# One load for both experts' offsets on TensorE, and a later place for the last turns and ranks of a routed expert layer

## The edit

Four edits.

1. TensorE no longer loads the two offsets of a unit one by one, with a check of bounds, at the head of gate_up(k). A new function weights_of(k) loads both in one instruction without a check, and stands behind gate_up(k-1), ahead of turn_hidden(k-2); that of unit 0 stands behind turn_rows(0).
2. MOE_STEPS: steps 34 and 35 now both stand in unit 4 (they were in 3 and 4), steps 36 and 37 both in unit 5 (were 5 and 6), and steps 38 to 45 in units 6 to 13 (were 7 to 14). RANK_AT puts the two last ranks a step later, which is the same unit as before (12 and 13); the slots follow in the same unit instead of the next. The table of part 1 starts in unit 13 instead of 14, and the place of the last scatters in GpSimd's program follows (their order is the same).
3. In VectorE's step the two seeds of a layernorm group stand ahead of the slot and table operations instead of behind them. Only step 33 has both.
4. SETS: the factors are made for tiles 0 to 19 at once, then 20 to 23, 24 to 27, 28 to 31 (before 0 to 15, 16 to 19, and so on). A tile is combined a unit earlier: tile t in unit 24 + t, so that tile 19, with the factors, falls into unit 43.

```diff
-SETS = [(0, TPS)] + [(t, t + 4) for t in range(TPS, NT, 4)]
+SETS = [(0, 20), (20, 24), (24, 28), (28, 32)]
...
-        RANK_AT[s_ + 1 + 3 * last_] = m_
+        RANK_AT[s_ + 1 + 4 * last_] = m_
...
-RANK_AT[8 * (NT // RT_TILES) + 12] = len(RANKED) - 1
+RANK_AT[8 * (NT // RT_TILES) + 13] = len(RANKED) - 1
...
-        TABLE_AT = (14, 18)
+        TABLE_AT = (13, 18)
...
-            COMBINE_AT.append(max([LAST_UNIT[part_of(t)] + 6] + [n + 1 for n in COMBINE_AT[-1:]]))
-        MOE_STEPS = {k: NT + i for i, k in enumerate((0, 1, 3, 4, 5, 6, 7, 8, 9, 10, 11, 12, 13, 14))}
+            COMBINE_AT.append(max([LAST_UNIT[part_of(t)] + 5] + [n + 1 for n in COMBINE_AT[-1:]]))
+        MOE_STEPS = {0: [NT], 1: [NT + 1], 4: [NT + 2, NT + 3], 5: [NT + 4, NT + 5]}
+        MOE_STEPS.update({k: [NT + k] for k in range(6, 14)})
...
-            def gate_up(k):
+            def weights_of(k):
                 ph, n = UNIT[k]
                 if n == 0:
                     pe.wait_ge(tb_ops, ph * TB_OPS + TB_ROWS)
-                for h in range(2):
-                    i = 2 * n + h
-                    expert[k, h] = pe.value_load(tab[0:1, ph, 1, i:i + 1], min_val=0, max_val=(E - 1) * EW)
+                offsets = nc.values_load_multi_w_load_instructions(
+                    tab[0:1, ph, 1, 2 * n:2 * n + 2], engines=[mybir.EngineType.PE], min_val=0, max_val=(E - 1) * EW,
+                    skip_runtime_bounds_check_because="the smaller of an expert's number and seven, times a constant")[1]
+                for h, offset in enumerate(offsets):
+                    expert[k, h] = offset
+
+            def gate_up(k):
                 pe.wait_ge(xl_done, k + 1)
                 wait(pe, h_done, k - 1)
...
             turn_rows(0)
+            weights_of(0)
             for k in range(NU):
-                if k in MOE_STEPS:
-                    step(MOE_STEPS[k])
+                for s in MOE_STEPS.get(k, ()):
+                    step(s)
                 if k + 1 < NU:
                     turn_rows(k + 1)
                 if k:
                     gate_up(k)
+                if k + 1 < NU:
+                    weights_of(k + 1)
+                if k:
                     turn_hidden(k - 1)
```

More of the change, by code:

```diff
@@ L681, in _ @@
             for k in range(NU):
-                if k in MOE_STEPS:
-                    step(MOE_STEPS[k])
+                for s in MOE_STEPS.get(k, ()):
+                    step(s)
                 if 2 <= k < 10:
                     sort_rows(14 + k)
-                if 14 <= k < 18:
-                    sort_rows(2 * k - 4)
-                    sort_rows(2 * k - 3)
+                if 13 <= k < 17:
+                    sort_rows(2 * k - 2)
+                    sort_rows(2 * k - 1)
             for t in range(NT):
@@ L1151, in _ @@
                     rows_made(k - 2)
-                if k and k in MOE_STEPS:
-                    routing_exps(MOE_STEPS[k])
+                if k:
+                    for s in MOE_STEPS.get(k, ()):
+                        routing_exps(s)
             hidden_out(NU - 1)
@@ L1351, in step @@
                     dve.bn_aggr(mv[:, ((t - 1) // 4) % 2, (t - 1) % 4, :], st6[:, (t - 1) % 4, :]).then_inc(mv_done, 1)
-                if s in SLOT_AT:
-                    for n in range(SL_OPS):
-                        slot_op(SLOT_AT[s], n)
-                for n in range(*TABLE_0.get(s, (0, 0))):
-                    if s < 30:
-                        table_op(0, n)
                 g = ln_group(s)
@@ L1367, in step @@
                                       ALU.mult, ALU.add).then_inc(ln_seed, 1)
+                if s in SLOT_AT:
+                    for n in range(SL_OPS):
+                        slot_op(SLOT_AT[s], n)
+                for n in range(*TABLE_0.get(s, (0, 0))):
+                    if s < 30:
+                        table_op(0, n)
                 for n in range(*ops[0]):
@@ L1464, in _ @@
                 if k == 0:
-                    step(MOE_STEPS[k])
+                    step(NT)
                 if k + 1 < NU:
```

## The program it belongs to

```python
x = layernorm(x + attention(x, Wq, Wk, Wv, Wo))      # window of 128 on both sides, 16 query, 4 key heads of 8
logits = x @ router                                   # (tokens, 8)
p = softmax(logits); w, idx = top_k(p, 2); w = softmax(w)
h = silu(x @ gating[e]) * (x @ up[e])                 # 128 -> 256 for an expert e
y = sum over the token's two experts of w * (h @ down[e])
out = layernorm(x + y)
```

## Where the time went without the edit

| | before |
|---|---|
| median of 3 runs | 572.67 |
| lowest, highest | 571.6, 575.29 |
| the profiled execution | 575.41 |
| its span, first to last instruction | 573.8 |
| busy share of the span: PE, DVE, ACT, POOL | 84%, 63%, 52%, 42% |
| attention ends, first unit starts (TensorE) | about 375 |
| last unit's matmuls end | about 544 |
| last gather issued | 563 |

### Profiler output for the unedited kernel

The page is one execution under the profiler, slowest core; times in us unless marked ns, Lnnn a source line. Parts: engine busy times, 40 slices in busy tenths (PEclk is TensorE's granted clock), DMA queues, the critical chain, the costliest instruction groups (busy, mean ns, idle before and its releaser), DMA issues.

```text
span 573.8 us, 12084 instructions
## 1 busy us (share of the span) xinstructions
PE 483.0 (84%) x3865; PEld 296.8 (52%) x3865; DVE 363.3 (63%) x825; ACT 301.1 (52%) x516; POOL 241.3 (42%) x329
## 2 busy tenths in 40 slices
PE   4399899899999999999998988977978899999700
PEld 3264345445454454445454444456867788888500
DVE  1366567778676496668688677652354645677784
ACT  2125455566556455466566466732575555555462
POOL 2131051752532232232746763007701727754772
PEclk9999798999999797799999799967998999999955
DMA  6343116126207225215205130111421445542362
GB/s 164 58 75 72 29 48 149 29 49 148 40 12 174 40 66 121 34 43 121 53 18 83 54 88 21 39 46 47 133 79 54 138 141 159 135 124 71 91 168 59
DMA packets 83948, 46.93 MB, mean 82 GB/s; under 512 B 40496, under 2 KB 79408, under 8 KB 83120
## 3 DMA queue, kind: packets, MB, share of 16 engines
q1 hardware_dynamic: 65216, 31.04, 24.4%
q0 software_dynamic: 4096, 8.40, 5.4%
q10 hardware_dynamic: 14576, 6.72, 4.3%
HBM read 26.47 MB, written 19.40 MB: 80 GB/s over the span
## 4 chain that ended last, share of the span: by engine, by line
PE 57%; DVE 17%; issue 10%; DMA 6%; SPq 3%; POOL 3%; ACT 3%; ACTq 0%; POOLq 0%; DVEq 0%
PE pV L790 12%; DVE mp L1328 7%; PE pX L982 6%; PE pX L962 5%; PE pX L715 5%; PE pX L964 4%; PE pX L963 4%; DMA xt<-xT 3%; DVE rden L1375 3%; PE pX L754 3%; PE pV L973 3%; PE pM L809 2%; PE pX L766 2%; PE pX L745 2%; SPq L435 2%
## 5 line engine op out<-in xcount | busy, mean ns | idle before, releaser
L1328 DVE TENSOR_REDUCE mp<-pX 128x4 f32<-128x1024 f32 (+4 forms) x128 | 149.1, 1187 | 84.4 <-PE pX L719 68.2
L1056 ACT ACTIVATE probs<-pX 128x1024 f32<-128x1024 f32 x152 | 152.6, 1023 | 91.3 <-PE pX L745 75.9
L790 PE MATMUL pV<-probs,vx 128*32 128x512 f32 (+1 forms) x736 | 90.7, 591 | 0.0
L647 POOL DMA_INDIRECT xs<-xr,slot x64 | 63.0, 985 | 44.6 <-DVE ends L1248 26.2
L659 POOL DMA_INDIRECT probs<-ys,source x64 | 64.0, 1001 | 38.1 <-issue 35.4
L715 PE MATMUL pX<-kx,q 48*128 48x512 f32 (+4 forms) x256 | 61.4, 479 | 9.4 <-DMA q<-q_scr 9.4
L754 PE MATMUL pX<-q,kx 50*128 50x512 f32 x248 | 63.0, 505 | 2.5 <-DVE mp L1328 2.0
L1421 DVE TENSOR_TENSOR probs<-probs,pX 128x512 f32<-128x512 f32 x44 | 30.3, 688 | 43.0 <-ACT probs L1118 43.0
L715 PEld LDWEIGHTS pX<-kx,q 48*128 48x128 f32 x256 | 26.2, 203 | 47.7 <-issue 36.1
L962 PE MATMUL pX<-we,qh 128*128 x88 | 41.0, 466 | 11.6 <-issue 9.5
L982 PE MATMUL pX<-we,probs 128*128 x352 | 47.6, 279 | 0.7 <-ACT vx L1130 0.7
(11 more groups left out here) (151 smaller groups left out, 832.5 us busy)
## 6 DMA issues: line engine op xcount, KB each, us to landing
q<-q_scr SPq DMA_DIRECT2D x46, 128.0 KB, 4.3
xt<-xs SPq DMA_DIRECT2D x88, 64.0 KB
ys<-vx ACTq DMA_DIRECT2D x44, 128.0 KB, 1.9
xt<-xT SPq DMA_DIRECT2D x8, 512.0 KB, 5.9
q_scr<-qh SPq DMA_DIRECT2D x32, 64.0 KB
q<-stage SPq DMA_DIRECT2D x128, 2.0 KB
xr<-x SPq DMA_DIRECT2D x8, 256.0 KB, 6.4
raw<-wgu SPq DMA_DIRECT2D x4, 512.0 KB, 5.7
```

The costliest lines, as they stand in the source:

```text
L647: pool.indirect_dma_start(xs[ph][:, :], bass.IndirectOffsetOnAxis(ap=slot[:, t, k:k + 1], axis=0), tile(t), None, bounds_check=ROWS - 1, o ...
L790: mm = pe.matmul(pV[row:row + 32, cols], vx[:, chunk, pr, :], src[:, pr, cols], start=n == 0, stop=True, skip_group_check=True)
L1056: act.activation(dst, src[:], ACT.Exp).then_inc(exp_done, 1)
L1328: dve.tensor_reduce(mp[:, t % 2, 0, :, i, :], src[:, :, 0:2 * n].rearrange("p r (c v k) -> p r v c k", v=NV, k=32), AX.XY, ALU.max).then_i ...
```

## Timing with the edit

Change in run time: -3.7%.

| | before | changed |
|---|---|---|
| median, lowest to highest | 572.41, 571.6 to 575.29 | 557.75, 550.63 to 562.97 |
| the profiled execution | 575.41 | 554.92 |
| its span | 573.8 | 553.3 |
| units 0 to 37, gate to gate | 140.3 | 123.6 |
| end of the span behind unit 37's gate | 57.75 | 57.7 |

The changed kernel is faster: 0.9634 of the time before, with a 95% interval of 0.9541 to 0.9727 (the ratio leaves the two longest of the four executions out as disturbed). The forecast was 554.0 with 549.5 to 563; the median is 3.75 above the forecast.

The account below looks back on a forecast made before the run. Bound: GpSimd's gather queue, restarting 6.3 us after unit 37 starts, so shorter units 0 to 37 count one for one. Gains 5.9 + 5.6 + 3.5 + 3.6 = 18.6 take the median from 572.67 to 554; range 549.5 to 563.

Parts of the forecast that it names:

- The bound: GpSimd's gather queue sets the end: start of unit 37, plus 6.3 to the restart, plus 51.4 us.
- The load is hidden: TensorE's one offsets load behind gate_up(k), 0.5 us, hides under 1.4 us of gate matmuls; costed at nothing.
- The rival on the other side: Load not hidden, each of 44 units pays: 573 at 0.5 us each, 606 at 1.4; chance 0.09.
- The period of 3.02: Length of a unit once loads are hidden, taken as 3.02 us rather than the best period seen, 2.99.
- The rival that another loop holds the unit: ScalarE and VectorE passing each unit to and fro keep it at 3.23 us: 560; chance 0.13.
- Units 1 to 7: Hidden loads, early seeds and moved steps end the norm wait; unit 7's gate at 405.3 against 411.20: gain 5.9 us.
- the first rival: Clock falls in units 4 and 5, 1.7 us each fall: 555.8, with two 557.5; chance 0.17.
- Units 7 to 13: No mask wait or clock fall in unit 12; 19.5 us against 25.1: gain 5.6.
- The page's drain: Rival that ScalarE drains at each of four table switches, 1.38 us bare each: 559.6; chance 0.03.
- Units 13 to 20: Seven units at 3.02 plus 0.2: 21.3 us against 24.8, a gain of 3.5.
- a slack of 1.7: Rows of unit 20, at most 15.1 us after the scatters, there by 441; unit 19 asks at 442.8: not binding.
- Behind unit 37, seeds, sets: End behind the last gather unchanged, part 2's results hidden, new sets cost nothing there; seeds first: 1.7 us earlier.

Follow-up runs that it names:

- load_only: Kernel before with only the offsets' edit (one unchecked load, behind gate_up(k-1)): units 0 to 37 127.83 us, median 564.54.
- form_old_place: Changed kernel with the new single load at the old place, ahead of the gate: units 0 to 37 125.76 us, median 561.09, ratio 0.975.
- step34_unit3: Changed kernel with steps 34 and 35 in units 3 and 4 again: units 0 to 37 122.82 us, median 557.78, ratio 0.9784.
- two_turns: Changed kernel with two turns (step 34: logits too) issued in one go, one ScalarE copy for both: units 0 to 37 118.20 us, median 558.98.
- two_turns_again: Kernel with two turns in one go and one copy, repeated with more executions: units 0 to 37 118.21 us, median 553.54, ratio 0.9658.
- rest_only: Changed kernel with the old pair of checked loads back at the head of gate_up: units 0 to 37 140.70 us, median 570.62.

## Afterwards

### Why the prediction was right, and where its terms were off

**The bound: right.** The end was to be the start of unit 37 plus 6.3 plus 51.4. It was 6.31 and 51.4, and in all the kernels above, with units 0 to 37 from 118 to 141, the end lay 57.55 to 58.11 behind unit 37. Everything could be judged from one place, the start of unit 37.

**The load is hidden: right, and safer than was said.** It was costed at nothing by four instructions that left no gap in the earlier trace rows. The pair in the new place shows that 1.4 is hidden there in the steady part, and load_only that the edit alone brings the period to 2.96. The rival on the other side (each unit pays) is out. The period of 3.02 was taken 0.06 too long: units 20 to 37 took 50.3 instead of 51.3, a gain of 4.6 for 3.6. The rival that another loop holds the unit is out by the same number. I also saw only one cause, the move. The forecast did not ask which half of the edit does it; form_old_place says either.

**Units 1 to 7: the mechanism right, one term missing.** Taking off the 3.68 by which attention differs, the starts forecast for units 1 to 7 were 377.5, 381.3, 384.9, 390.5, 394.8, 398.6 and 401.6. Measured: 377.45, 380.59, 384.52, 390.59, 396.52, 400.33 and 403.28. The waits were read from the earlier trace rows as 1.15, 0.4 and 1.15 and came as 1.07, 0.32 and 1.10. Up to unit 4 all is within 0.7. Then unit 4 to 5 took 5.93 where 4.3 was reckoned: the clock fell to its low level in unit 4, the gate's matmul 0.78 instead of 0.49. That is the first rival, one fall of the two, priced at 1.7 from unit 12 of before. It had 0.17, because one gap of 1.14 in the earlier trace rows had not brought the clock down; but unit 4 has two gaps and small matmuls between them, like unit 12 of before in the earlier trace rows, and that was the nearer row. It isn't a rule: in step34_unit3 waits of 1.56 and 0.35 with small matmuls between them left the clock at 1.00 (379 to 387), and in load_only the 1.34 ahead of the ranks did. What decides it stays open. 31.2 for 29.6, a gain of 4.2 for 5.9.

**Units 7 to 13: right, 0.6 too good.** No wait on the mask, no fall of the clock; the ranks and the gate in unit 12 of the changed kernel:

```profile
419.14 0.18 PE L829 MATMUL pM<-msk,mask 128*128 128x32 bf16 x1
...
419.82 0.49 PE L967 MATMUL pX<-we,qh 128*128 x1
```

20.1 for 19.5. Two pairs of switches of ScalarE's table (to Exp and back) were put at 0.4 each, the ranks at 0.3. Four units are longer than 2.96. 8 to 9 and 9 to 10 take 3.50 and 3.64: 1.2 for the first pair of switches. 11 to 12 and 12 to 13 take 3.49 and 3.58, but 0.5 and 0.25 of that stand between the first rank matmul and the gate (419.14 to 419.82 and 423.02 to 423.40, where turns and gate alone are 0.14 apart): 0.8 for the ranks, and 0.4 for the second pair, as forecast. So the first pair and the ranks were put too low, by 0.8 and 0.5; the crowding of unit 13 (0.3) didn't come in this stretch, and the shorter period (6 x 0.06) gives 0.4 back. Of the first pair's 1.2 the rows show 0.5 as idle time, on two buffers:

```profile
409.50 0.41 PE L946 MATMUL pX<-cst,xt 128*128 128x128 f32 x2 [0.30 <-DVE ql L1425]
...
411.58 0.66 PE L978 MATMUL pV<-cst,probs 128*128 128x128 f32 x4 [0.20 <-DVE probs L1431]
```

The page's drain, 1.38 a switch (the Trainium skill, "ScalarE: Activation LUTs", What ACT_TABLE_LOAD costs), would have added 5.5 over the four switches. All that the six units show above 2.96 each is 20.12 - 17.76 = 2.4, ranks included. This trace doesn't agree with the page, and the rival is out.

The forecast tied the fall of the clock in unit 12 to the mask. load_only still waits for the mask and its clock doesn't fall: most of this stretch's gain, 4.2 of 4.95, comes with the loads alone.

**Units 13 to 20: 0.6 too good, and the slack was not there.** 21.9 for 21.3. The period there is 2.96 but for two units. From unit 14 to 15 it is 3.60: VectorE's slots of the last rank and the first operations of the table of part 1, thirteen small ones from 426.33 to 429.26 without a pause, stand ahead of the low halves. This is the crowding that the prediction put at 0.3 in unit 13:

```profile
429.74 0.41 PE L946 MATMUL pX<-cst,xt 128*128 128x128 f32 x2 [0.41 <-DVE ql L1425]
```

The other is 18 to 19, 3.48, the wait of 0.3 to 0.9 for the rows of unit 20. The prediction had a slack of 1.7 there: the slots ready 1.2 behind unit 13's gate, 15.1 from the scatter of tile 24 to the turns, the turns asked for 18.0 behind that gate. In the changed kernel the first scatter is issued at 426.20, 2.8 behind unit 13's gate (423.40): 1.6 later than reckoned, since VectorE has three routing operations and a hidden of the next unit ahead of the slots (they start at 423.71), and the scatter follows only 0.8 behind their end. The turns come at 442.13, 15.9 behind the scatter and waited for, 0.9 longer than the row of before had it. They are asked for at 441.83, 0.4 later than reckoned. 1.7 - 1.6 - 0.9 + 0.4 = -0.4, about the wait that the row shows (0.30).

```profile
426.20 0.97 POOL L648 DMA_INDIRECT xs<-xr,slot  x1 [17.12 <-DVE ends L1258]
```

"At most 15.1" was wrong in form: that row had no wait behind it to show when the rows had landed, but also held no case in which more DMAs ran beside it (0.47 of the queues' time in this stretch, 0.42 before). That the traffic is the reason for the 0.9 is only argued.

**Behind unit 37, seeds, sets: nothing, as costed for the sets; the seeds were mis-sized.** The first gathers start at 455.13, 6.9 behind unit 21's gate (448.25) where 6.3 was reckoned, and the queue is idle for 5.13 before the restart where seven were reckoned: less slack, but still slack. The last results of part 2 are sent at 520.16, 18.3 behind the restart (21 reckoned), well ahead of tile 28. The seeds were credited with 1.7 of the norm's 2.5 us of earliness. The norm did come earlier, but by then the step had moved to unit 4, where ScalarE's copy sets the time; the experiment that undoes them costs nothing.

**The sum.** 4.2 + 4.95 + 2.96 + 4.6 = 16.8 against 18.6: unit 4's clock -1.7, units 7 to 20 -1.2, period +1.0. What is left of the 3.75 between forecast and median is 1.9. It is put down to attention, of which the forecast had one execution to go by; no trace shows the executions that were only timed. That the profiled execution came out below its own forecast (554.92 for 556.8) is luck: its attention was 3.7 shorter, which is no part of the sum.

**What the prediction did not see: the edits carry each other.** It gave a sum of parts, 5.9 of units 0 to 7 to the moved steps, seeds and loads alike. In fact the three other edits are worth nothing together while the old loads stand: they gain 3.2 in units 7 to 20 and lose 3.7 in units 0 to 7, where each wait for a copy has 1.1 to 1.25 of bare loading behind it; and with the loads gone they free 6.4 in unit 2 to 3 (10.34 to 3.93) and give 5.4 back in units 3 to 6 (10.44 to 15.81). The stall had been moved, from GpSimd's norm to ScalarE's copies. Only two_turns takes it away.

### What to carry to other kernels

Here a load of registers cost nothing behind the six gate matmuls in the steady part, even at 1.4, and 1.1 to 1.25 of its 1.4 behind a wait; so put it right behind the longest run of matmuls that doesn't need it, ahead of anything that waits, and make it short as well. Where several small results share one bank with a copy between them, moving them together traded one wait for others here; made in one go into different columns, with one count and one copy, they left no wait (26.4 for 31.2 in units 0 to 7). And judge such edits on the stretch they touch, from start to start: here it repeats to 0.6 or better while the whole run scatters by ten microseconds and more.

### What the runs showed of the hardware

The granted clock in attention differs from execution to execution of the same instructions: its mean up to unit 0 was 0.88 to 0.96 in these traces. The start of unit 0 lay anywhere between 367.5 and 386.4, 5% of the stage. But the one does not explain the other by itself: 0.92 went with 367.53 (step34_unit3), 0.91 with 386.42 (two_turns), 0.89 with 377.64 (two_turns_again). What else moves it stays open. The executions of the kernel before, beside those of this study, ran from 567.3 to 583.3.

What a gap costs in clock does not follow from its length alone. In load_only the granted clock was 0.50 from 386.7 to 389.5, behind the long wait, 0.68 from there to 394, and full in the next stretch; in rest_only, with gaps of 1.0 to 1.25 in two units running, it was 0.67 over the nine microseconds from 395 to 404. In step34_unit3 a wait of 1.56 left it at 1.00 (379 to 387).

The spacing of indirect DMAs on GpSimd's queue, 1.00 to issue and 0.30 between two, was the same in all the kernels: 40.7 for 31 steps here (501.91 to 542.61), 40.6 in the earlier trace rows, and 40.4 to 41.0 in all fourteen traces.
